# First of two mixture layers: from dense masked chunks in three passes to slots routed by expert in fp32

### What is the reference?

```python
def _L0_ffn_ref(x, router_w, w1, w2, w3):       # N 4096, C 128, 8 experts, H 341, top 2
    flat = x.reshape(-1, C)
    probs = jax.nn.softmax(flat @ router_w.T, axis=-1)
    topk_probs, topk_idx = jax.lax.top_k(probs, TOP_K)
    topk_probs = topk_probs / (jnp.sum(topk_probs, axis=-1, keepdims=True) + 1e-09)
    onehot = jax.nn.one_hot(topk_idx, N_EXPERTS, dtype=flat.dtype)
    gates = jnp.einsum('nk,nke->ne', topk_probs, onehot)
    h1 = jnp.einsum('nc,ehc->neh', flat, w1)
    h3 = jnp.einsum('nc,ehc->neh', flat, w3)
    h = jax.nn.silu(h1) * h3
    y = jnp.einsum('neh,ech->nec', h, w2)
    return jnp.einsum('ne,nec->nc', gates, y)

x = x + _L0_gnn_ref(_layernorm(x), adj, L0_gnn_a)
x = x + _L0_ffn_ref(_layernorm(x)[None], ...)[0]
x = x + _L1_gnn_ref(_layernorm(x), adj, L1_gnn_W, L1_gnn_a)
x = x + _L1_ffn_ref(_layernorm(x)[None], ...)[0]
```

### What was edited?

`mix_silu` is replaced by `mix_routed`, in five steps. (1) In four rounds of 8 tiles the rows are normalised, the two experts of each token chosen, and a position in its expert's region is worked out. (2) Each row, with its gate and its destination in 8 extra words, is written twice to a DRAM tensor by indirect transfers issued by GpSimd, 128 rows of 544 bytes each, 64 in all. (3) A table of 71 visits (128 slots of one expert each) is worked out; unused slots are filled with zeros. (4) Each visit loads its slots, multiplies them in fp32 by the weights of its own expert, which registers pick, and writes 128 rows of y to a second DRAM tensor by an indirect transfer. (5) The two results of each token are read back and added to `x_sb`. The visits are written out one by one. The rest: names of semaphores, 4-tile norm statistics of the first mixture no longer made in the attention before it, the clearing of the semaphores in the second attention, and one more wait in the second mixture.

```diff
-def mix_silu(nc, norm, ins, ahead, ahead_landed, x_sb, ident, signals):
+SLOTS = P
+REGION = N + SLOTS
+SPARE = E8 - 1
+VISITS = 2 * N // SLOTS + SPARE
+ROW = C + 8
+HIDW = 3 * P
+RING0 = 8
+ROUND = 8
+ROUNDS = TILES // ROUND
...
+def mix_routed(nc, ins, ahead, ahead_landed, x_sb, ident, ones, power, signals, own, kept):
...
+        @block.sync
+        def _(sp):
+            signals.clear(sp)
...
+            sp.wait_ge(table_ready, 1)
+            for x in range(E8):
+                first = sp.value_load(fill_at[0:1, x:x + 1], min_val=0, max_val=(E8 - 1) * REGION + N)
+                sp.dma_start(slots[bass.ds(first, SLOTS), :], fill[:, x, :]).then_inc(filled, 16)
+            sp.wait_ge(filled, 16 * (E8 + 1))
+            for k in range(2):
+                sp.wait_ge(scattered[k], 16 * 2 * ROUND * ROUNDS // 2)
+            for j in range(VISITS):
+                first = sp.value_load(row_at[0:1, j:j + 1], min_val=0, max_val=E8 * REGION + (SPARE - 1) * SLOTS)
+                if j >= RING0:
+                    sp.wait_ge(returned[j % RING0], 16 * (j // RING0))
+                sp.dma_start(xs[:, j % RING0, :], slots[bass.ds(first, SLOTS), :]).then_inc(xs_landed[j % RING0], 16)
+            for k in range(RING0):
+                sp.wait_ge(returned[k], 16 * len(range(k, VISITS, RING0)))
+            by_token = weighted[0:2 * N, :].rearrange("(k p t) c -> p k (t c)", k=2, p=P)
+            for g in range(GROUPS):
+                wait(sp, added, g - 2)
+                sp.dma_start(back[:, g % 3, :, :], by_token[:, :, g * GN:(g + 1) * GN]).then_inc(back_landed[g % 3], 16)
...
+            def scatter(g):
+                pool.wait_ge(placed, g + 1)
+                pool.wait_ge(copied, g + 1)
+                for t in range(ROUND):
+                    for k in range(2):
+                        nc.gpsimd.indirect_dma_start(
+                            slots[:, :], bass.IndirectOffsetOnAxis(ap=slot_i[:, g % 2, k, t:t + 1], axis=0),
+                            sent[:, g % 2, k, t, :], None).then_inc(scattered[g % 2], 16)
+            def give_back(j):
+                pool.wait_ge(rows_ready, j + 1)
+                to = xs[:, j % RING0, DEST:DEST + 1].bitcast(I32)
+                nc.gpsimd.indirect_dma_start(weighted[:, :], bass.IndirectOffsetOnAxis(ap=to, axis=0),
+                                             rows[:, j % RING0, :], None).then_inc(returned[j % RING0], 16)
...
+            def activate(j):
+                act.wait_ge(h1_made, j + 1)
+                wait(act, a_done, j - 1)
+                nc.scalar.activation(silu[:, j % 2, :], ps_h1[j % 2][:, 0:HID0], ACT.Silu).then_inc(silu_done, 1)
+            def take_a(j):
+                act.wait_ge(a_turned, j + 1)
+                wait(act, y_made, j - 1)
+                nc.scalar.copy(aT[:, j % 2, :], ps_a[j % 2][:, 0:HIDW]).then_inc(aT_ready, 1)
...
+            def choose(g):
+                link = Chain(dve, route_chain, 21 * g)
...
+            for g in range(ROUNDS):
+                if g + 1 < ROUNDS:
+                    statistics(g + 1)
+                link = choose(g)
+                if g + 1 < ROUNDS:
+                    scale(g + 1)
+                position(g, link)
+            table()
+            take_x(0)
+            for j in range(VISITS):
+                product(j)
+                if j + 1 < VISITS:
+                    take_x(j + 1)
+                if j >= 2:
+                    take_rows(j - 2)
...
+            def turn_slots(j):
+                pe.wait_ge(xs_landed[j % RING0], 16 * (j // RING0 + 1))
+                wait(pe, x_ready, j)
+                nc.tensor.transpose(ps_x[:, 0:P], xs[:, j % RING0, 0:C], ident[:, :]).then_inc(xs_turned, 1)
+            def hidden(j, first1):
+                pe.wait_ge(x_ready, j + 1)
+                wait(pe, silu_done, j - 1)
+                nc.tensor.matmul(ps_h1[j % 2][:, 0:HID0], x_cols[:, j % 2, :], w1[:, bass.ds(first1, HID0)], start=True,
+                                 stop=True).then_inc(h1_made, 1)
+                wait(pe, a_done, j - 1)
+                nc.tensor.matmul(ps_h3[j % 2][:, 0:HID0], x_cols[:, j % 2, :], w3[:, bass.ds(first1, HID0)], start=True,
+                                 stop=True).then_inc(h3_made, 1)
+            def turn_a(j):
+                pe.wait_ge(a_done, j + 1)
+                wait(pe, aT_ready, j - 1)
+                for k in range(3):
+                    last = nc.tensor.transpose(ps_a[j % 2][:, k * P:(k + 1) * P], a[:, j % 2, k * P:(k + 1) * P], ident[:, :])
+                last.then_inc(a_turned, 1)
+            def out_of(j, first2):
+                pe.wait_ge(aT_ready, j + 1)
+                wait(pe, rows_ready, j)
+                for k in range(3):
+                    last = nc.tensor.matmul(ps_y[:, 0:C], aT[:, j % 2, k * P:(k + 1) * P],
+                                            w2[:, :, :].rearrange("p e h -> p (e h)")[:, bass.ds(first2 + k * P, P)],
+                                            start=(k == 0), stop=(k == 2))
+                last.then_inc(y_made, 1)
...
+            words = [pe.value_load(whose_i[0:1, w:w + 1], min_val=0, max_val=E8 ** PACK - 1) for w in range(WORDS)]
+            def expert(j):
+                return pe.snap((words[j // PACK] >> (3 * (j % PACK))) & (E8 - 1), min_val=0, max_val=E8 - 1)
+            at2 = {}
+            turn_slots(0)
+            for j in range(VISITS):
+                x = expert(j)
+                at1, at2[j] = pe.snap(x * HID0), pe.snap(x * HIDW)
+                hidden(j, at1)
+                if j + 1 < VISITS:
+                    turn_slots(j + 1)
+                if j >= 1:
+                    turn_a(j - 1)
+                if j >= 2:
+                    out_of(j - 2, at2[j - 2])
```

More of the change, by code:

```diff
@@ L329, in _ @@
                 add(BLOCKS - 1)
-            norm.root(pool, 0)
+            if last:
+                norm.root(pool, 0)
         @block.scalar
@@ new lines, in mix_routed @@
+        m, s, p1, p2, km, inv = (buf("gate_" + name, [P, ROUND]) for name in ("m", "s", "p1", "p2", "km", "inv"))
+        slot_f, slot_i = buf("slot_f", [P, 2, ROUND]), buf("slot_i", [P, 2, 2, ROUND], I32)
+        counted = buf("counted", [P, ROUNDS + 1, E8])
+        here = buf("here", [P, E8])
+        rank, start_of = buf("rank", wide), buf("start_of", wide)
+        dest = buf("dest", [P, 2, TILES], I32)
+        fill = buf("fill", [P, E8 + SPARE, ROW])
+        column, part_no, before = buf("column", [P, P]), buf("part_no", [P, 1]), buf("before", [P, P])
@@ L979, in mix_silu @@
+        packed, octal = buf("packed", [P, WORDS]), buf("octal", [P, PACK])
+        xs = buf("xs", [P, RING0, ROW])
+        x_cols = buf("x_cols", [P, 2, P])
+        silu, a = buf("silu", [P, 2, HID0]), buf("a", [P, 2, HIDW])
+        aT = buf("aT", [P, 2, HIDW])
+        rows = buf("rows", [P, RING0, C])
+        back = buf("back", [P, 3, 2, GROUP * C])
         ps_h1 = [psum(f"h1_{i}") for i in range(2)]
         ps_h3 = [psum(f"h3_{i}") for i in range(2)]
-        ps_g = [psum(f"g_{i}") for i in range(2)]
@@ L995, in mix_silu @@
-        y_turned = sem("y_turned")
-        y_taken = sem("y_taken")
-        block = ctx.enter_context(nc.Block())
[L999 to L1007, removed]
+        ps_a = [psum(f"a_{i}") for i in range(2)]
@@ new lines, in mix_routed @@
+        ps_x, ps_y = psum("x"), psum("y")
+        cleared, padded, w2_landed, rank_landed = sem("cleared"), sem("padded"), sem("w2_landed"), sem("rank_landed")
+        constants = sem("constants")
+        stats_done, var_ready, eps_added, rstd_ready, xn_ready = (sem(name) for name in (
+            "stats_done", "var_ready", "eps_added", "rstd_ready", "xn_ready"))
+        copied, turned, xT_ready, logits_made, shifted, exped = (sem(name) for name in (
+            "copied", "turned", "xT_ready", "logits_made", "shifted", "exped"))
@@ L1009, in _, with over @@
+        a_turned, aT_ready, y_made, rows_ready = sem("a_turned"), sem("aT_ready"), sem("y_made"), sem("rows_ready")
+        returned = [kept.named(f"returned{k}") for k in range(RING0)]
+        back_landed = [sem(f"back_landed{k}") for k in range(3)]
+        half_added, added = sem("half_added"), sem("added")
+        block = ctx.enter_context(nc.Block())
+        def over(a, n=E8):
+            return a.unsqueeze(2).to_broadcast([P, a.shape[1], n])
         @block.sync
         def _(sp):
-            sp.wait_ge(owner_zeroed, 1)
@@ L1012, in _ @@
-            sp.dma_start(owner_stage[0:2 * E8, :], ins["owner"]).then_inc(owner_landed, 16)
-            sp.dma_start(every(w2_stage), ins["L0_ffn_w2"].rearrange("(h p) c -> p h c", p=P)).then_inc(w2_landed, 16)
-            sp.dma_start(rank[:, :, :], ins["rank"]).then_inc(rank_landed, 16)
             signals.clear(sp)
+            for k in range(ROUND // GROUP):
+                sp.dma_start(rank[:, k * GROUP:(k + 1) * GROUP, :], ins["rank"]).then_inc(rank_landed, 16)
```

(203 more changed lines are left out.)

245 lines of the change are left out of this document (80 added, 165 removed).

### What does the profiler show before the change?

How to read it: one execution, slowest core, us unless ns; L and a number is a source line. 1 busy time by engine, 2 the same in 40 slices (tenths; PEclk the granted TensorE clock), 3 DMA queues, 4 the chain that set the end, 5 groups by cost and what they waited for, 6 DMA issues and landing times. The chain is left out here.

```text
span 1689.1 us, 22775 instructions
## 1 busy us (share of the span) xinstructions
PE 1354.0 (80%) x7963; PEld 1176.3 (70%) x7963; DVE 1266.1 (75%) x1991; ACT 805.0 (48%) x1065; POOL 857.8 (51%) x511
## 2 busy tenths in 40 slices
PE   5128787779959999999999872687877894999998
PEld 5127776769937777777777672677777893777776
DVE  4758889898967787778776647989999784656655
ACT  5347687766645545544554211455454654222320
POOL 1016677678945554555455400786878783211220
PEclk9658899899969999999999756998999995999999
DMA  9999999970010000000000400211110000000000
GB/s 291 297 276 291 274 289 264 310 223 1 1 39 1 1 1 1 1 1 0 0 1 1 162 1 0 101 54 47 51 47 4 1 1 1 7 7 7 12 7 13
DMA packets 119368, 130.35 MB, mean 77 GB/s; under 512 B 71169, under 2 KB 76177, under 8 KB 118993
## 3 DMA queue, kind: packets, MB, share of 16 engines
q1 hardware_dynamic: 119264, 129.04, 26.0%
HBM read 93.37 MB, written 18.87 MB: 66 GB/s over the span
## 5 line engine op out<-in xcount | busy, mean ns | idle before, releaser
L308 POOL TENSOR_TENSOR L0p<-L0p,L0adj 128x1024 f32<-128x1024 f32 x120 | 262.0, 2197 | 179.9 <-DVE L0p L507 179.9
L1146 POOL TENSOR_TENSOR mix_ag_lo<-mix_ag,mix_ag_hi 128x512 fp32r<-128x512 f32 x176 | 228.1, 1296 | 216.4 <-ACT mix_ag_hi L1107 216.1
L308 POOL TENSOR_TENSOR L1p<-L1p,L1adj 128x1024 f32<-128x1024 f32 x120 | 261.8, 2196 | 147.3 <-DVE L1p L507 147.3
L632 PE MATMUL L0o<-L0hrow,L0p 128*128 128x129 f32 x2048 | 257.0, 287 | 54.8 <-ACT L0p L375 54.7
L632 PE MATMUL L1o<-L1hrow,L1p 128*128 128x129 f32 x2048 | 251.9, 283 | 49.8 <-ACT L1p L375 49.8
L632 PEld LDWEIGHTS L0o<-L0hrow,L0p 128*128 128x128 f32 x2048 | 246.7, 201 | 64.4 <-ACT L0p L375 63.4
L632 PEld LDWEIGHTS L1o<-L1hrow,L1p 128*128 128x128 f32 x2048 | 241.6, 197 | 59.3 <-ACT L1p L375 59.0
L375 ACT ACTIVATE L1p<-L1p,L1s 128x1024 f32<-128x1024 f32 x128 | 145.8, 1147 | 163.3 <-POOL L1p L308 155.3
L1175 DVE TENSOR_TENSOR mix_a<-mix_h,mix_s 128x512 f32<-128x512 f32 x176 | 121.2, 689 | 97.4 <-PE mix_g L1045 84.1
L375 ACT ACTIVATE L0p<-L0p,L0s 128x1024 f32<-128x1024 f32 x128 | 146.2, 1146 | 87.4 <-POOL L0p L308 84.0
L486 DVE SCALAR_TENSOR_TENSOR L0region<-L0adj,L0s,L0region 128x1024 f32<-128x1024 fp8e5 x124 | 159.4, 1285 | 32.1 <-DMA L0adj<-L0rows 26.3
(11 more groups left out here) (220 smaller groups left out, 2293.8 us busy)
## 6 DMA issues: line engine op xcount, KB each, us to landing
L0chunk<-in_adj SPq DMA_DIRECT2D x128, 512.0 KB, 6.5
adj_turned<-L0adj SPq DMA_DIRECT2D x32, 512.0 KB, 8.2
L1adj<-adj_turned SPq DMA_DIRECT2D x32, 512.0 KB, 3.3
L0ahead_w<-in_L_ffn_w SPq DMA_DIRECT2D x2, 1408.0 KB, 13.3
x_sb<-in_x SPq DMA_DIRECT2D x4, 512.0 KB, 5.0
out<-x_sb SPq DMA_DIRECT2D x8, 256.0 KB, 2.2
L1ahead_wd_a<-in_Wd_by_unit SPq DMA_DIRECT2D x1, 1024.0 KB, 8.1
L1ahead_wd_b<-in_Wd_by_unit SPq DMA_DIRECT2D x1, 1024.0 KB, 9.2
```

What stands on the lines that cost most here:

```text
L308: nc.gpsimd.tensor_tensor(slot, slot, edges(n), ALU.add).then_inc(pool_masked, 1)
L632: done = nc.tensor.matmul(out_at(r), p[:, n % RING, r * P:(r + 1) * P], hrow[:, t, :], start=False, stop=(t == TILES - 1 and r in (2, 5, 7)))
L1146: nc.gpsimd.tensor_tensor(ag_lo[:, i, :], ag[:, c % 2, :], ag_hi[:, i, :].bitcast(F32), ALU.subtract).then_inc(lo_done, 1)
```

### What were the times without the change?

| | us |
|---|---|
| time, median of 3 runs (lowest, highest) | 1689.67 (1689.5, 1691.29) |
| the profiled execution's own time, its span | 1690.86, 1689.1 |
| busy in the span: PE, PEld, DVE, ACT, POOL | 1354.0, 1176.3, 1266.1, 805.0, 857.8 |
| mean granted TensorE clock, share of full speed | 0.91 |
| POOL, low halves of the gated product, x176 | 228.1 |
| DVE, product of h3 and silu, x176 | 121.2 |
| ACT, silu, x176 | 105.1 |

### What was expected?

TensorE was taken to bound the first mixture, about 480 us. Its replacement summed to 15 + 12 + 90 + 8 + 220 + 25 = 370 us, plus 30 us for handovers: 400 us, 80 us less, so 1610 us, between 1540 and 1695 us.

### Did it help?

The kernel now needs 8.5% less time.

The kernel went from 1690.45 us (median of 4 runs, 1689.5 to 1691.29) to 1545.76 us (median of 4, 1544.59 to 1548.69): 144.7 us less, a ratio of 0.9147 with a 95% interval of 0.9132 to 0.9161. Lines of the page of the kernel after: span, the matmul engine's share, the granted clock in 40 slices, and the costliest groups of the new mixture (busy us, mean ns | idle before, releaser).

A forecast was written before the change was run, and what follows sets the result against it.

The forecast's parts named there:

- TensorE bounds the mixture, and all of its work there is removed.: First mixture, about 480 us: PE busy 192 of 200 us in its middle, all that work removed at once.
- What replaces it lies on the path.: New first mixture: everything replacing the old work adds to the time, since the second attention waits for x.
- Start and constants 15 us, the first round of routing 12 us.: Start of the new mixture: about 15 us, then some 12 us for the exposed first round of small chained operations.
- 64 indirect transfers, 70 to 107 us, say 90.: Routing: GpSimd sets the pace with 64 transfers, upper bound 1.67 us each, lower two thirds of it; say 90 us.
- Visits of 3.1 us (128 rows of one expert each), 71 of them, 220 us.: Expert visits: 2.7 us of TensorE each, 3.1 us with registers and waits; 71 visits make 220 us.
- The 275 ns that I took for an fp32 matmul: Basis for the matmul times in a visit: an fp32 matmul of 129 columns takes 275 ns.
- The 0.4 us that I had added for registers and waits: Each visit: allowance raising 2.7 us of TensorE to 3.1 us.
- 30 us for handovers that do not overlap.: New first mixture: 30 us added to the 370 us sum of its stages, making 400 us.
- the forecast of 1610 us: Whole kernel: predicted time 1610 us, between 1540 and 1695 us, chance of faster 0.82.
- The strongest way to the other side: the lower clock in the visits, or 3 us an indirect transfer.: Visits at TensorE's lower clock, or GpSimd over 3 us per transfer: kernel about 1730 us; chance of slower 0.16.

### Why was the prediction right, and where its size was off?

The main cause of the measured outcome: each row is multiplied by the two experts it chose and no longer by all eight, which cut TensorE's busy time in the first mixture from 447 to 221 us, and the mixture from 480.2 to 335.8 us; these 144.4 us are nearly all of what the kernel gained (144.7 us by the medians). The change of number format that came with it works against it: with fp32 in place of the three passes, and all experts for all rows as before, the kernel took 1754.02 us, 61 us more than the kernel before in the same rounds (1692.62 us). Counted from there, the rest of the change, the routing, gives 208 us (1754.02 to 1545.76 us). Routed rows with three passes were not run, so what the format costs within the routed kernel stays open.

Point by point:

- "TensorE bounds the mixture, and all of its work there is removed." Right. In the middle of it PE was busy 192 of 200 us at the full clock, and lengthening its matmuls alone lengthened the kernel (to 1754.02 us).
- "What replaces it lies on the path." Right. The routing (27 + 93 us), the visits and the reading back (about 20 us) follow each other, and the layers behind kept their length (737 and 735 us).
- "Start and constants 15 us, the first round of routing 12 us." The sum of 27 us met the 26.9 us to the first transfer by luck: the first scaling of rows started 7.7 us in (479.57 us), and from it to the first transfer it took 19.3 us.
- "64 indirect transfers, 70 to 107 us, say 90." The stretch took 92.6 us. GpSimd issues one every 1.26 us, so 64 need 81 us; the rest is two gaps of 5.6 us between rounds, in each of which GpSimd's inverse root takes 2 us. The profile gave the root as the cause of VectorE's wait there; moving it among the transfers changed nothing (1545.57 us), and moving the release of the transfers ahead of the scaling that waits for the root and for the landing of earlier transfers took 9 us off (1537.06 us). That 90 us came so near is in part luck: its bounds came from another GpSimd operation, and the gaps were not foreseen.
- "Visits of 3.1 us (128 rows of one expert each), 71 of them, 220 us." This term was mis-sized: 2.615 us, 192 us in all. TensorE's own work in a visit was put at 2.7 us (0.75 for y, 1.3 for h1 and h3, 0.66 for four transposes) and is 2.26 us (0.67, 1.15 and 0.44), as the run shows in which only VectorE's copy of the next rows went ahead of its product (1521.00 us, PE without a gap). I had added lengths of records, and in a dense stream they overlap. The 275 ns that I took for an fp32 matmul of the first attention is moreover the length of one of its two records (2048 records for 1024 matmuls); that it lies near the 0.23 us which such a matmul takes in a dense stream there (32 records in 3.74 us, from 300.93 us on, in the kernel before) is luck. What set 2.615 us was a ring of waits: h1, h3, the product of h3 and silu on VectorE, behind it in VectorE's order the copy of the next rows, and the next h1, which needs this copy. The 0.4 us that I had added for registers and waits is near the 0.36 us that this ring cost, but the ring itself was not foreseen.
- "30 us for handovers that do not overlap." This term did not exist as a sum on top: the table (565.5 to 571.7 us) and the zero fill (572.7 to 581.0 us) lie under the last two rounds of transfers, and the first h1 of a visit starts 5.0 us after the last transfer. These 30 us and the 28 us of the visits are nearly all of the 64 us between the forecast of 1610 us and the 1545.76 us measured.
- "The strongest way to the other side: the lower clock in the visits, or 3 us an indirect transfer." The lower clock came, but in the routing, where PE was granted half of full speed and was busy 27 of 93 us. It reached into the first two visits, which took 3.87 us each; the others took 2.5 to 2.6 us at the full clock. Indirect transfers took 1.26 us and are hidden in the visits: sending each return twice left the time where it was (1549.03 us).

A page of the Trainium skill bears on the format: "FP8 and Floating Point Precision", section TensorE Precision Notes, says that true fp32 makes four passes through the array. The traces come near that: in the dense kernel with fp32 matmuls a chunk of three such matmuls of 512 columns and one single pass takes 2.81 us where nothing else stands between (641.21 to 644.02 us). The kernel before shows 0.23 us from one pass to the next (ten passes from 640.51 to 642.83 us). An fp32 matmul so takes (2.81 - 0.23) / 3 = 0.86 us, 3.7 single passes, and three passes take 0.69 us.

### What carries over to other kernels?

Routing rows to their own experts pays where TensorE bounds the dense form and the freed time exceeds the new serial stretch; here 226 us of PE's time were freed and about 82 us given back to routing, waits and reading back. In a pipeline over visits, copy the next operand ahead of work that waits for this visit's result: in VectorE's stream the other order made a ring that cost 0.36 us a visit, and one exchange of statements gave 25 us. When a wait of several conditions is named after one engine, ask which other condition ends at the same time before moving that engine's work.

### What did the runs show of the hardware?

An indirect transfer of 128 rows holds GpSimd for 0.96 us, and the next follows 0.30 us later, with rows of 544 bytes and of 512 bytes alike. Landing came 2.2 to 2.3 us after the issue, by the median of the profile's transfers. The Trainium skill, "Perfetto Trace Analysis", section Per-instruction lifecycle, says that for a transfer issued by GpSimd the profile's end is that of descriptor generation, and that the movement of the data is not in it. This case agrees as far as it shows, that the landing comes after the recorded end: in the run with GpSimd's root moved among its transfers, the last transfer of the first round was issued at 518.96 us and recorded for 0.96 us, and the scaling that waits for its landing started at 521.35 us, 1.4 us after the recorded end.

An fp32 matmul shows as two instructions (142 for the h1 of 71 visits). In the run with VectorE's copy ahead of its product, in which PE had no gap, an h1 of 341 columns led the next matmul by 0.58 us, though each of its two records lasts 0.45 us: the lengths of records are not to be added up.
